# Four 32-row tiles of TensorE in step, each on its own bank, in place of full-height tiles of 32 columns

## The edit

The contraction is now 32 rows high everywhere. A convolution's group g uses the row tile g of the array and its own bank g: for 6 shifts one matmul of 32 rows by 128 columns (4 phases by 32 output channels), and for the outer 3 + 3 shifts (3 packed steps) four matmuls of 32 by 32, side by side. x_half keeps x in order with a border of 4, and the first convolution reads it with a step of 4 elements; the transfers that regrouped x are gone, and x is split in one instruction over 2048 elements per engine. A mixing has its row tile q on phase q: 4 groups by 3 passes of 32 by 128. For that three quarters of the mixing matrices are copied to other partitions (turned), for 4 batches at a time, by 12 transfers for each stage. TensorE's instructions are issued one step of row tile 0, one of 1, one of 2, one of 3, and so on, so that all four end a stage together (SKEW = 0); each row tile waits for its own bank at the first step of a stage. The preparation is rewritten for these layouts: taps in place of the banded matrices, other terms for the mixing matrices (made with full-height matmuls of 256 columns), and the work for stages 2 and 3 stands behind turn 0's convolution. Waits on banks and the order of stages in a turn are otherwise as before.

```diff
+EDGE = K // 2
+SHIFTS = K + PH - 1
+WHOLE = range(PH - 1, K)
+PACKED = 3
+SKEW = 0
+CHUNK = 4
+WAIT = 2
+PIECES = G * (PH - 1)
+JR = 8
+J = P // JR
...
-        conv0_in = [sb(f"conv0_in{s}", [P, G, 2, N + 2], F16) for s in range(2)]
...
+        x_half = [sb(f"x_half{s}", [P, 2, L + 2 * EDGE], F16) for s in range(2)]
+        mix_in = [sb(f"mix{l}_in", [P, G, 2, N], F16) for l in range(2)]
+        conv1_in = sb("conv1_in", [P, 2, PH, N + 2], F16)
...
+            def turn(l, chunk, piece):
+
+                g, q = divmod(piece, PH - 1)
+                q += q >= g
+                first = CHUNK * chunk
+                sp.dma_start(turned[l][CG * q:CG * (q + 1), chunk % 2, :, g],
+                             mats[l][CG * g:CG * (g + 1), first:first + CHUNK]).then_inc(turned_loaded[l][chunk % 2], 16)
...
-                if i + 1 < NB:
-                    move_x(i + 1)
+                chunk, at = i // CHUNK + 1, i % CHUNK
+                if at >= WAIT and chunk < NB // CHUNK:
+                    if chunk >= 2:
+                        sp.wait_ge(product[1], PH * CHUNK * (chunk - 1))
+                        sp.wait_ge(product[3], PH * CHUNK * (chunk - 1))
+                    each = PIECES // (CHUNK - WAIT)
+                    for l in range(2):
+                        for piece in range(each * (at - WAIT), each * (at - WAIT + 1)):
+                            turn(l, chunk, piece)
...
+            def high_x(b):
                 s = b % 2
+                act.wait_ge(x_scale_ready, b + 1)
+                if b >= 2:
+                    act.wait_ge(product[0], G * (b - 1))
+                nc.scalar.activation(x_half[s][:, HI, EDGE:EDGE + L], x_in[b % XB][:], ACT.Copy, scale=scale[:, b:b + 1]
+                                     ).then_inc(x_high, 1)
...
+                    for q in range(PH):
+                        evacuate(1, m0, q, conv1_in[:, HI, q, 1:N + 1], MIX[q])
+                if i + 1 < NB:
+                    high_x(i + 1)
                 if c0 is not None:
+                    for g in range(G):
+                        evacuate(0, c0, g, mix_in[0][:, g, HI, :], CONV[g])
+                if i == 0:
+                    high_taps(1)
+                    high_terms(1)
+                    high_mats(1)
                 if m1 is not None:
                     if m1 == 0:
                         act.wait_ge(bias3_ready, 1)
+                    for q in range(PH):
+                        output(m1, q)
+                if c1 is not None:
+                    for g in range(G):
+                        evacuate(2, c1, g, mix_in[1][:, g, HI, :], CONV[g])
...
+            def low_x(b):
+                dve.wait_ge(x_high, b + 1)
+                half = x_half[b % 2][:, :, EDGE:EDGE + L]
+                nc.vector.scalar_tensor_tensor(half[:, LO], x_in[b % XB][:], scale[:, b:b + 1], half[:, HI],
+                                               ALU.mult, ALU.subtract).then_inc(x_split, 1)
...
+            def mix(l, b, q):
+
+                rows = slice(CG * q, CG * (q + 1))
+                chunk = b // CHUNK
+                pe.wait_ge(split[2 * l], G * (b + 1))
+                if b % CHUNK == 0:
+                    pe.wait_ge(turned_loaded[l][chunk % 2], 16 * PIECES * (chunk // 2 + 1))
+                if l == 0 and b >= 2:
+                    pe.wait_ge(y_ready, PH * (b - 2) + q + 1)
+                if l == 1 and b + 1 < NB:
+                    pe.wait_ge(split[1], PH * (b + 1) + q + 1)
+                if l == 1 and b + 1 == NB:
+                    pe.wait_ge(y_ready, PH * (b - 1) + q + 1)
+                for g in range(G):
+                    by = mats[l][rows, b] if g == q else turned[l][rows, chunk % 2, b % CHUNK, g]
+                    for n, (w, x) in enumerate(PASSES):
+                        first, final = g == 0 and n == 0, g == G - 1 and n == len(PASSES) - 1
+                        last = nc.tensor.matmul(MIX[q][:], by[:, w, :], mix_in[l][rows, g, x, :], start=first, stop=final,
+                                                tile_position=(CG * q, 0))
+                        if final:
+                            last.then_inc(product[2 * l + 1], 1)
+                        yield
+
+            def conv(l, b, g):
+
+                rows = slice(CG * g, CG * (g + 1))
+
+                def moved(x, shift):
+                    if l == 0:
+                        return x_half[b % 2][rows, x, shift:shift + PH * (N - 1) + 1:PH]
+                    return conv1_in[rows, x, shift % PH, shift // PH:shift // PH + N]
+
+                def whole(shift, n, first, final):
+                    w, x = PASSES[n]
+                    last = nc.tensor.matmul(CONV[g][:], taps_half[l][rows, w, shift, :], moved(x, shift), start=first, stop=final,
+                                            tile_position=(CG * g, 0))
+                    if final:
+                        last.then_inc(product[2 * l], 1)
+
+                def parts(early, n, first, final):
+
+                    w, x = PASSES[n]
+                    for q in range(PH):
+                        shift = early if q <= early else early + K
+                        cols = slice(CG * q, CG * (q + 1))
+                        last = nc.tensor.matmul(CONV[g][cols, :], taps_half[l][rows, w, shift, cols], moved(x, shift),
+                                                start=first, stop=final, tile_position=(CG * g, CG * q))
+                    if final:
+                        last.then_inc(product[2 * l], 1)
+
                 if l == 0:
+                    pe.wait_ge(x_split, b + 1)
+                    if b >= 2:
+                        pe.wait_ge(split[2], G * (b - 2) + g + 1)
                 else:
+                    pe.wait_ge(split[1], PH * (b + 1))
                     if b + 1 < NB:
+                        pe.wait_ge(split[0], G * (b + 1) + g + 1)
                     else:
+                        pe.wait_ge(split[2], G * (b - 1) + g + 1)
+                whole_steps = [(shift, n) for shift in WHOLE for n in range(len(PASSES))]
+                before = SKEW * (G - 1 - g)
+                for at, (shift, n) in enumerate(whole_steps[:before]):
+                    whole(shift, n, at == 0, False)
+                    yield
+                for early in range(PACKED):
+                    for n in range(len(PASSES)):
+                        parts(early, n, before == 0 and early == 0 and n == 0, False)
+                        yield
+                for at, (shift, n) in enumerate(whole_steps[before:]):
+                    whole(shift, n, False, at == len(whole_steps) - before - 1)
+                    yield
+
+            def row(r, turns):
+
+                for i in turns:
+                    m0, c0, m1, c1 = steps_of(i)
+                    if m0 is not None:
+                        yield from mix(0, m0, r)
+                    if c0 is not None:
+                        yield from conv(0, c0, r)
+                    if m1 is not None:
+                        yield from mix(1, m1, r)
+                    if c1 is not None:
+                        yield from conv(1, c1, r)
+
+            def side_by_side(turns):
+
+                rows = [row(r, turns) for r in range(4)]
+                busy, at = 4, 0
+                while busy:
+                    busy = 0
+                    for r in range(4):
+                        if at >= SKEW * r:
+                            busy += next(rows[r], "done") != "done"
+                        else:
+                            busy += 1
+                    at += 1
...
+            make_mats(1)
+            pe.wait_ge(mats_split, J)
+            side_by_side(range(1, TURNS - 1))
+            side_by_side(range(TURNS - 1, TURNS))
```

More of the change, by code:

```diff
@@ L102, in build @@
         att_up = [sb(f"att_up{l}", [P, NB]) for l in range(2)]
-        att_high = [sb(f"att_high{l}", [P, NB], F16) for l in range(2)]
-        att_terms = [sb(f"att_terms{l}", [P, NB], F16) for l in range(2)]
+        att_half = [sb(f"att_half{l}", [P, 2, NB], F16) for l in range(2)]
+        att_terms = [sb(f"att_terms{l}", [P, 2, JR, NB], F16) for l in range(2)]
         row_top = sb("row_top", [P, 4])
@@ L111, in build @@
         bias_sum = sb("bias_sum", [P, 2])
+        expert_top = [sb(f"expert_top{l}", [P, 2]) for l in range(2)]
         chain_scale = sb("chain_scale", [P, 1])
@@ L226, in load_x @@
                 if b >= XB:
-                    sp.wait_ge(x_split, PH * (b - XB + 1))
+                    sp.wait_ge(x_split, b - XB + 1)
                 sp.dma_start(x_in[b % XB][:], t["x"][b]).then_inc(x_loaded[b % XB], 16)
[L230 to L238, removed]
             def store(b):
@@ L242, in store @@
                 sp.dma_start(out[b], y_out[b % 2][:]).then_inc(y_stored[b % 2], 16)
[L244 to L254, removed]
+            def turn(l, chunk, piece):
[4 more added lines that the diff above has]
```

(148 more changed lines are left out.)

507 lines of the change are left out of this document (159 added, 348 removed).

## The program it belongs to

```python
def conv_stage(x, c, weight, c_weight, bias):        # weight (128, 32, 9)
    out = lax.conv_general_dilated(x, weight, window_strides=(1,), padding=[(4, 4)],
                                   dimension_numbers=('NCH', 'OIH', 'NCH'), feature_group_count=4)
    return x + out + jnp.einsum('nd,od->no', c, c_weight)[:, :, None] + bias[None, :, None]

def mix_stage(x, e, W0, b0, W1, b1, W2, b2, weight, bias_k):   # weight (8, 128, 128, 1)
    h = gelu(gelu(e @ W0 + b0) @ W1 + b1)
    att = softmax(h @ W2 + b2)
    return (x + jnp.einsum('boi,bih->boh', jnp.einsum('bk,koi->boi', att, weight[..., 0]), x)
            + (att @ bias_k)[:, :, None])
```

## Where the time went without the edit

| | |
|---|---|
| time, median of 3 | 709.9 us (707.86 to 710.09) |
| the profiled execution's own time | 709.1 us |
| its span | 707.2 us |
| granted TensorE clock, mean | 0.986 |
| TensorE matmuls busy | 642.4 us (91%), 12676 instructions |
| TensorE weight loads busy | 308.5 us (44%) |
| VectorE busy | 544.8 us (77%) |
| ScalarE busy | 552.4 us (78%) |
| share of DMA engines' time, main queue | 53.7% |

### Profiler output for the unedited kernel

How to read it: one execution, slowest core, us unless ns; L and a number is a source line. 1 busy time by engine, 2 the same in 40 slices (tenths; PEclk the granted TensorE clock), 3 DMA queues, 4 the chain that set the end, 5 groups by cost and what they waited for, 6 DMA issues and landing times.

```text
span 707.2 us, 27842 instructions
## 1 busy us (share of the span) xinstructions
PE 642.4 (91%) x12676; PEld 308.5 (44%) x12676; DVE 544.8 (77%) x845; ACT 552.4 (78%) x673; POOL 18.0 (3%) x66
## 2 busy tenths in 40 slices
PE   3346578999999999999999999999999999999996
PEld 2116233444444444444454444444444444444442
DVE  5862764898888888888887888888888888787841
ACT  3433435888888888988998888888888888999676
POOL 0000000000000000000000000000000000000000
PEclk9999977999999999999999999999999999999999
DMA  8566332456465565566666555555555666444412
GB/s 344 173 98 108 81 95 68 127 164 170 139 182 163 175 175 165 171 180 182 181 176 178 131 164 163 158 169 166 173 171 165 178 181 181 121 121 121 122 62 120
DMA packets 48773, 108.92 MB, mean 154 GB/s; under 512 B 5520, under 2 KB 38544, under 8 KB 40464
## 3 DMA queue, kind: packets, MB, share of 16 engines
q1 hardware_dynamic: 48656, 107.14, 53.7%
HBM read 37.92 MB, written 33.55 MB: 101 GB/s over the span
## 4 chain that ended last, share of the span: by engine, by line
PE 55%; DVE 21%; ACT 12%; DMA 7%; SPq 3%; issue 1%; ACTq 0%; DVEq 0%
PE bank L612 31%; DVE x_half L405 9%; PE bank L627 8%; PE bank L682 8%; ACT x_half L296 7%; DMA conv_in<-x_half 6%; PE bank L667 5%; DVE mix_in L412 4%; DVE conv_in L412 3%; SPq L237 3%; ACT mix_in L309 2%; ACT y_out L316 1%; DVE mats L467 1%; PE bank L730 1%; DMA x_in<-in_x 1%
## 5 line engine op out<-in xcount | busy, mean ns | idle before, releaser
L612 PE MATMUL bank<-conv_in,toep_half 128*32 128x512 f16 x6144 | 363.9, 385 | 11.6 <-DMA conv_in<-x_half 7.9
L612 PEld LDWEIGHTS bank<-conv_in,toep_half 128*32 128x32 f16 x6144 | 163.7, 97 | 197.0 <-issue 36.0
L412 DVE SCALAR_TENSOR_TENSOR mix_in<-bank,mix_in 128x512 f16<-128x512 f32 x256 | 174.1, 688 | 85.1 <-ACT mix_in L309 84.9
L309 ACT ACTIVATE mix_in<-bank 128x512 f16<-128x512 f32 x256 | 149.7, 599 | 103.6 <-PE bank L612 59.6
L296 ACT ACTIVATE x_half<-x_in,scale 128x512 f16<-128x512 f32 x128 | 175.9, 1382 | 5.0 <-DVE scale L400 4.1
L405 DVE SCALAR_TENSOR_TENSOR x_half<-x_in,scale,x_half 128x512 f16<-128x512 f32 x128 | 179.2, 1401 | 0.1
L316 ACT ACTIVATE y_out<-bank,bias,y_scale 128x512 f32<-128x512 f32 x128 | 167.5, 1542 | 1.7
L412 DVE SCALAR_TENSOR_TENSOR conv_in<-bank,conv_in 128x512 f16<-128x512 f32 x128 | 82.4, 686 | 35.0 <-ACT conv_in L309 35.0
L627 PE MATMUL bank<-conv_in,toep_half 64*32 64x512 f16 x3072 | 95.5, 378 | 0.0
L667 PE MATMUL bank<-mix_in,mats 128*32 128x512 f16 x1536 | 88.5, 379 | 3.2 <-DVE mix_in L412 3.2
L682 PE MATMUL bank<-mix_in,mats 128*32 128x512 f16 x1536 | 89.0, 379 | 0.0
(11 more groups left out here) (122 smaller groups left out, 130.6 us busy)
## 6 DMA issues: line engine op xcount, KB each, us to landing
x_in<-in_x SPq DMA_DIRECT2D x32, 1024.0 KB, 8.7
conv_in<-x_half SPq DMA_DIRECT2D x256, 128.0 KB, 3.6
out<-y_out SPq DMA_DIRECT2D x32, 1024.0 KB, 5.7
toep<-in_toep SPq DMA_DIRECT2D x2, 768.0 KB, 8.3
experts<-in_experts SPq DMA_DIRECT2D x2, 512.0 KB, 10.7
expert_rows<-in_expert_rows SPq DMA_DIRECT2D x2, 512.0 KB, 11.3
y_out<-rows_high SPq DMA_DIRECT2D x16, 64.0 KB
y_out<-rows_low SPq DMA_DIRECT2D x16, 64.0 KB
```

Of the source, the lines that this page charges most:

```text
L309: nc.scalar.activation(dst, bank[:], ACT.Copy, scale=DOWN).then_inc(high[k], 1)
L412: nc.vector.scalar_tensor_tensor(half(LO), bank[:], DOWN, half(HI), ALU.mult, ALU.subtract).then_inc(split[k], 1)
L612: last = nc.tensor.matmul(CONV[q][CG * g:CG * (g + 1), :], toep_half[l][:, w, g, m, CG * q:CG * (q + 1)], of[:, g, x, m:m + N], start=star ...
```

## On the chip

New time over old: 1.360, so slower.

The changed kernel takes 964.1 us (963.96 to 968.63) against 710.0 us, ratio 1.360 with a 95% interval of 1.355 to 1.365: 254 us slower. The prediction was 715 us, 688 to 742.

A forecast was written before the change was run, and what follows sets the result against it. TensorE sets the pace: per half turn (one convolution's packed block to the next's), fewer slots (512 full-array columns each) save 0.67 us, waiting adds 0.75; 64 half turns add 5 us. With the start unchanged: 715 us, range 688 to 742.

The forecast's parts named there:

- The sum: TensorE's half turn: 27 convolution and 12 mixing slots at 222 ns, 8.66 us, plus 0.75 us wait, 9.41 us.
- the strongest way to a slower end: First convolution's moving operand, read with a step of four: a tenth lost in its 27 slots, 19 us more, 734 us.
- sixteen 32x32 tiles fit in a slot: Packed convolution steps: 128 matmuls with 32x128 weights took 1.3 us, 10 ns each, so sixteen take 163 ns.
- The wait from being in step: Next convolution's first step: four banks' evictions take 3.4 us against a mixing of 2.67 us; TensorE stands 0.75 us.
- the forecast figure: TensorE's half turn in the new kernel: 9.41 us against 9.33 us before.
- The saving of three slots in 42: TensorE's half turn: 39 slots in place of 42, 8.66 us, 0.67 us less.
- The start, taken as unchanged within 15 us: Rebuilt preparation ahead of the turns: about 110 us before, taken as unchanged within 15 us.

## Looking back

### Why the prediction was wrong

**The main cause is the stepped read, which was taken to be free.** The sum gave all 39 slots of a half turn the same 222 ns. But the first convolution now reads its 512 fp16 columns with a step of 4 elements, and on TensorE that doubles the slot: 452 ns where the second convolution, by the same code and the same tiles, has 217. That is 27 x 235 ns = 6.3 us for each of 32 convolutions, 203 of the 254 us. Two runs show it from both sides: the kernel before with nothing but this step added went from 709.7 to 924.2 us, and the changed kernel without it (contiguous reads) fell from 964.1 to 825.5 us. The prediction named the step as the strongest way to a slower end, but sized it, without a row for it, at a tenth more for these slots, 19 us; it is ten times that. The step of 4 fp32 elements by which ScalarE read x (1382 ns for 512 elements; contiguous it takes 2023 ns for 2048, 506 for as many) stood in the profile before as a warning, and the change moved the regrouping from there, where it hid behind TensorE, to TensorE itself, which sets the pace.

The Trainium skill, SBUF — State Buffer, in the note on cachelines under "Door 1: The DMA port swizzle", has 16-byte lines that give full bandwidth with two or more hits in a line, and says that bf16 can be strided up to 8 elements for free. Its limit does not agree with this case: with a step of 4 fp16 elements, two columns in each line, the slot doubles to 452 ns, and even with a step of 2, four columns in each, it is 228 ns against 217. The measurement decides.

Both steps cost the same by the memory that is read over: 452 ns for 512 columns of 8 bytes and 228 ns for 512 of 4 are 0.11 ns a byte. Contiguous columns would take 114 ns by that, and take 217. Why it is so stays open; the two steps cannot tell a cost by the byte from one by the line of memory.

**A second cause, not foreseen: gaps in the packed steps.** The prediction argued that sixteen 32x32 tiles fit in a slot because 128 matmuls in a row took 10 ns each. They do fit while instructions are there: 132 packed matmuls took 2.1 us, 16 ns each. But those 128 were one short burst; nine packed slots hold 288 matmuls and weight loads, and TensorE runs dry, waiting for its instructions. Without the step it stood for up to 3.1 us, and after one gap of 3 us it went on at a granted clock of 0.6. There were 36 such gaps in the steady turns, 62 us, and every one ended 1.2 to 1.6 us after a packet of instructions had landed by DMA. With the loads of x and the stores of y cut to 16 of 2048 columns as well, the gaps were 21 us and the time 748.9 us, 77 lower; with the packed steps replaced by whole ones instead there was none, at 821.0 us with 123 us more of slots. So the packed steps make the gaps and busy DMA engines lengthen them: without the step a gap had a mean of 1.0 us with the engines idle and 2.2 us with them busy. As an estimate, a packet holds some 250 instructions (34251 matmuls and weight loads over 136 packets), which packed slots use up in 1.7 us, and in these gaps it took 2.3 to 2.7 us from the start of a packet to TensorE going on even with idle DMA engines. In the changed kernel itself the stepped slots use up instructions half as fast, and it shows only 29 us of these gaps; they grow once the step is gone, which is why taking it away gave back 139 and not 203 us. The Trainium skill, Advanced Engine Details and Errata, section "ISA Cache", has lines of 16 KB, 256 instructions; the instruction packets of 2.23 MB / 136 = 16 KB agree with it.

**The wait from being in step was right.** Forecast: 0.75 us in each half turn, because four banks finished together are evicted one after another. Measured: 0.77 us ahead of the second convolution, and a half turn without step and gaps of 9.41 us, the forecast figure. That it agrees to the last digit is luck: 39 slots took 217 ns and not 222, 0.2 us less, and 0.95 us and not 0.75 was lost around them. With the row tiles three steps apart the kernel without the step took 34.6 us less, 1.1 us a turn. The saving of three slots in 42 was right as well; the wait uses it up, against 9.33 us before.

**The start, taken as unchanged within 15 us, held.** Worked out as the forecast did it, span less 32 turns, it is 962.2 - 32 x 26.09 = 127 us against 707.2 - 32 x 18.48 = 116: 12 us more. The first eviction of the output begins 19 us later, but three stepped convolutions lie ahead of it; without the step it begins at 142.1 us, against 128.6 before and 147.7 in the changed kernel. One thing did become dearer: ScalarE's and VectorE's writes of the mixing matrices, now in another order, take 2669 and 2761 ns each against 602 and 681 before, sixteen times, and VectorE is busy with them for 38.6 us against 9.9. Other parts became shorter; which ones was not tried.

The turns between 150 us and 40 us before the end grew from 18.94 to 26.67 us in the mean, 7.7 more, and that adds up so, as an estimate: 6.3 for the step; 1.7 less, for 78 slots at 217 ns instead of 84 at 222; 1.8 for what the two waits on evictions cost; 1.0 for the gaps; 0.3 less, for waits that the turns before had; and some 0.6 left for the slower clock after gaps and what was not traced.

### What to carry to other kernels

A layout that is regrouped off the path, by engines that wait anyway, must not be regrouped by the access pattern of the engine that sets the pace, unless that read has been timed: here one contiguous and one stepped matmul side by side would have shown it. Fewer slots in the array are worth little if each slot holds so many instructions that they are used up faster than they are fetched, and busy DMA engines make that worse; look for idle time put down to "issue" in the dense stretches, and for a packet of the instruction queue that lands just before it ends. Where tiles finish several banks at once, count the evictions of the last bank against the work that lies between.

### What the runs showed of the hardware

- TensorE's moving operand of 512 fp16 columns: contiguous 217 ns a slot, a step of 2 elements 228 ns, a step of 4 elements 452 ns; in full-height tiles of 32 columns the step of 4 costs likewise (twelve slots 5.69 us against 2.8).
- Four row tiles on four banks run fully side by side: 72 matmuls of 32x128, 18 in each row tile, in 3.91 us; sixteen 32x32 tiles nearly so, 132 matmuls in 2.1 us, 16 ns each, where a sixteenth of 217 is 14.
- In and just behind stretches of 32 instructions in a slot TensorE idled up to 3.1 us on "issue", and each of the 36 such gaps without the step ended 1.2 to 1.6 us after a 16 KB packet of instructions had landed; also with the DMA engines otherwise idle (12 of them). The granted clock was 0.59 to 0.60 in the 4 us after a gap of 3 us.
